# Which adds GpSimd does itself in the whole chunks of a two-layer interaction kernel, and where the halving and relu(c1) stand

## The chip, the cores and the metric

The kernel runs on the 8 cores of one Trainium2 chip. Every core takes 128 of the 1024 batch rows and works alone; nothing is exchanged between cores. The metric is the device time of the slowest core, in microseconds (us). Engine names in the profile: PE is TensorE (matmul; PEld its weight loads), DVE is VectorE, ACT is ScalarE, POOL is GpSimd, SP is SyncE, which here only issues DMAs.

## The reference

```python
e = stack([tbl_f[ids[:, f]] for f in range(32)], axis=1)      # [1024, 32 fields, 32 dims]
def cin(x0, filters):                                          # two layers, 128 channels each
    prev, outs = x0, []
    for W in filters:
        z = einsum('bhd,bmd->bhmd', x0, prev)                  # every pair (h, m) of fields and channels
        cur = relu(einsum('bpd,pn->bnd', z.reshape(b, h * m, d), W[0]))
        prev = cur
        outs.append(cur)
    return sum(concatenate(outs, axis=1), axis=-1)             # over the 32 dims
h = concatenate([cin(e, (filter_0, filter_1)), dense_ctx], axis=1)
y = relu(relu(h @ W_top1 + b_top1) @ W_top2 + b_top2) @ W_top3
```

The second layer is the large part: for each batch row, 32 fields times 128 channels of the first layer are contracted into 128 channels.

## The kernel before

A core's 128 batch rows go in 8 chunks (0 to 7) of 16 rows; 16 rows times 32 dims are 512 columns. Chunks 0 to 6 are called whole chunks; the last has an order of its own, which the change leaves alone.

**Second layer of a chunk.** It runs over 32 banks, 0 to 31. A bank is 4 fields (h to h+3) of one of 4 blocks of rows (k). For each bank TensorE does three matmuls (`fill`, lines 866 to 868) into one of 6 PSUM places that are used in turn (`ring`), so a bank's place comes free when the bank six before it has been read. The string `OWNER` says who reads: an "A" bank is multiplied by the embedding's columns on ScalarE and written to SBUF (`scale`, line 505); a "D" bank is multiplied and added up on VectorE by four instructions from PSUM (`mac`, line 667). Each whole chunk has 18 A banks and 14 D banks.

**Adding what ScalarE wrote.** The first A bank of each block starts the sums in `acc_pool`. The others go to one of six buffers (`scaled_t`, one of them in `w0_raw`), and two banks at a time are added into `acc_pool` from there: 7 adds a chunk, called the 1st to the 7th here (numbers 0 to 6 in the code). The 1st is ready when bank 9 is scaled, the 2nd at bank 12, then 15, 19, 23, 27 and 30. `DMA_ADDS` lists those that GpSimd issues as accumulating DMAs (line 380); the others it computes (line 382). GpSimd's queue is in order. An add waits for the add two before it, since both go to the same two blocks: for its landing if that was a DMA.

**Finishing a chunk**, during the next one. VectorE halves the sums (`halve`, line 680; it waits for the last two adds), GpSimd joins them with VectorE's own (line 389) and adds the two remaining parts to `c1` (line 395), together `finish`. ScalarE makes the high part of relu(c1) (`z1h`, line 439), VectorE the low one (`z1l`, line 673), and TensorE adds both to the row sums (`add_z1`).

**First layer of the chunk after**, beside all this. SyncE has written the gathered embeddings to DRAM scratch and loads them back spread out (`e4`, four `eshift`, two `e16`: 7 loads of 256 KB, lines 320 to 327). VectorE forms four products `prod` (line 611) and the 16-row product `p16`; ScalarE rounds them (`hi`, `x16`); VectorE takes the low parts (`lo`, line 617; `lo_16`, line 636); TensorE contracts them; ScalarE and VectorE make the parts `c0h` and `c0l` (line 642) of the result, with which TensorE's next chunk begins.

**Gathers.** GpSimd issues four indirect DMAs a chunk (line 348) for the chunk three ahead, at the adds that `POOL_GATHER` names. When all four have landed, SyncE writes the scratch and then loads.

All of this is one hand-written order: the tables of numbers at lines 75 to 82 say behind which bank each engine does what.

Of the kernel before, what the change touches and what calls it, by code (L numbers as in the profile page):

```python
# [46 lines left out]
LAST = CHUNKS - 1  # L47
# [24 lines left out]
OWNER_LAST = "AAADADAD" "ADADADAD" "AAADDAAD" "ADAADADD"  # L72


PE_TILE, PE_16, PE_Z1, PE_ECOL = (14, 16, 18, 20), 22, 28, 30
ACT_HI, ACT_16, ACT_ECOL, ACT_C0, ACT_KEEP, ACT_Z1 = (5, 7, 8, 11), 12, 31, 23, 27, 21
DVE_PROD, DVE_P16, DVE_LO, DVE_LO16 = (3, 5, 6, 8), 9, (10, 12, 13, 15), 16
DVE_HALVE, DVE_C0, DVE_Z0, DVE_Z1 = 15, 24, 29, 22
FIRST_LATE = 4
DMA_ADDS = (0, 1, 2, 3, 6)  # L80
POOL_GATHER = (0, 1, 2, 3)
POOL_FINISH, LAST_POOL_FINISH = (1, 1), (4, 5)

POOL_LO = [(0, 2), (0, 2)] + [()] * LAST

LAST_HALVE, LAST_Z1, LAST_Z1_LOW, LAST_Z1_ADD, LAST_ZT, LAST_TURN, LAST_KEEP = 11, 20, 22, 26, 27, 30, 31
# [46 lines left out]
ADDS_BEFORE = [sum(len(a) for a in ADDS[:c]) for c in range(CHUNKS + 1)]  # L133
BY_DMA = [ADDS_BEFORE[c] + j for c in range(LAST) for j in DMA_ADDS]
ADDED = [16 * sum(x % SUMS == at % SUMS for x in BY_DMA if x <= at) if at in BY_DMA
# [13 lines left out]
def build(nc, table, rows, w0, w1, consts, dense_t, wt1, wt2, wt3, bt2, scratch, out):  # L149
    with ExitStack() as ctx:  # L150
# [194 lines left out]
        def _(pool):  # L345
# [68 lines left out]
            for c in range(CHUNKS):  # L414
# [3 lines left out]
                for j in range(len(ADDS[c])):  # L418
                    add(c, j)
                    if c > 0:  # L420
                        for part in range(2):
                            if j == (POOL_FINISH if c < LAST else LAST_POOL_FINISH)[part]:
                                finish(c - 1, part)
                    for n, at in enumerate(POOL_GATHER):
                        if j == at and c + 3 < CHUNKS:
# [171 lines left out]
        def _(dve):  # L597
# [34 lines left out]
            def lo_16(r):  # L632

                cols = slice(*RUNS[r][1:])
                dve.wait_ge(x16_hi, r + 1)
                nc.vector.tensor_tensor(x16[F:2 * F, cols], p16[F:2 * F, cols], x16[F:2 * F, cols].bitcast(F32),
                                        ALU.subtract).then_inc(x16_ready, 1)

            def low_c0(r):
                c, cols = RUNS[r][0], slice(*RUNS[r][1:])  # L640
                dve.wait_ge(c0h_ready, r + 1)
                nc.vector.scalar_tensor_tensor(
                    out=c0l[:, c % 2, cols], in0=sums0(r), scalar=0.0, in1=c0h[:, c % 2, cols].bitcast(F32),
                    op0=ALU.max, op1=ALU.subtract).then_inc(c0l_ready, 1)
# [25 lines left out]
            def low_z1(c):  # L670

                dve.wait_ge(z1_hi, c + 1)
                nc.vector.scalar_tensor_tensor(out=z1l[:], in0=c1[:, c % 2], scalar=0.0, in1=z1h[:].bitcast(F32),  # L673
                                               op0=ALU.max, op1=ALU.subtract).then_inc(z1_ready, 1)

            def halve(c):
                for at in range(ADDS_BEFORE[c + 1] - 2, ADDS_BEFORE[c + 1]):
                    dve.wait_ge(dma_added[at % SUMS] if at in BY_DMA else pool_added, ADDED[at])
                s = acc_pool[:, c % 2]
                nc.vector.tensor_tensor(s[:, :, 0:2], s[:, :, 0:2], s[:, :, 2:4],  # L680
                                        ALU.add).then_inc(halved, 1)
# [14 lines left out]
            def iteration(c):  # L696
                late = FIRST_LATE if c == 0 else 0
                for i in range(BANKS1):
                    if c == 0 and i == 2:
                        low_c0(1)  # L700
                    if BANK[c][i][0] == "D":
                        mac(c, i)
                    if i == (DVE_HALVE if c < LAST else LAST_HALVE) and c > 0:
                        halve(c - 1)
                    if i == (DVE_Z1 if c < LAST else LAST_Z1_LOW) and c > 0:
                        low_z1(c - 1)
                    if c < LAST:
                        for item in range(TILES0):
                            if i == DVE_PROD[item] + late:
                                product(c + 2, item)  # L710
                        if i == DVE_P16 + late:
                            product_16(c + 2)
                        for item in range(TILES0):
                            if i == DVE_LO[item] + late and item not in POOL_LO[c + 2]:
                                sub(c + 2, item)
                        if i == DVE_LO16 + late:
                            lo_16(c + 2)
                        if i == DVE_C0 + late:
                            low_c0(c + 2)
                        if i == DVE_Z0 and c > 0:  # L720
                            sum_z0(c + 1)
                        if i == 0 and c == 1:
                            sum_z0(1)
                        for n, at in F1_AT.items():
                            if c == 0 and i == at + 2 and n not in F1_POOL:
                                low_f1(n)
                        if c == 0 and i == BANKS1 // 4 + 2:
                            sum_z0(0)
                    if c == LAST and i in LAST_FINISH:
                        finish_last(LAST_FINISH.index(i))  # L730
# [314 lines left out]
```

## Time and profile before

| | us |
|---|---|
| median of 3 runs | 248.36 (248.31 to 249.03) |
| the profiled execution, device time | 248.88 |
| its span on the slowest core (core 4) | 246.9 |
| spans of all cores | 243.3 to 246.9 |
| PE busy on the slowest core | 233.6 (95%) |
| DVE, ACT, POOL busy there | 219.5, 201.5, 155.2 |

The span is from a core's first to its last instruction; the device time of the execution is 2.0 us longer. The page of the profile gives busy times over the whole span, in which start, 7 whole chunks, the last chunk and the tail of dense layers are mixed, so the stretches of single chunks have to be read apart. A chunk is taken from the first matmul of its bank 0 to that of the next chunk; in what follows, +9.8 means 9.8 us after that start.

### The profile page before, as it was taken

Reading aid. Unit: us, or ns where it says so; the run is one execution under the profiler, and the core shown is the slowest. Engines: PE = TensorE matmul, PEld = TensorE weight load, DVE = VectorE, ACT = ScalarE, POOL = GpSimd, SP = SyncE. Lnnn points to the kernel's source line nnn. Section 1 sums busy time; section 2 is a strip of 40 time slices with the busy share of each in tenths; the row PEclk is TensorE's granted clock in tenths of the full one; section 3 lists DMA queues with packets and bytes.
Section 4 is the critical chain, followed back from the end, with each engine's and each line's share of the span. In section 5 each row is a group of like instructions: output and inputs, shape, how many; then the busy total and the mean of one; then the engine's idle time right before and its main releaser. Section 6 shows DMA issues by size and latency. Waiting matters only on the chain.

```text
span 246.8 us, 3840 instructions; the slowest of 8 cores (243.3 to 246.9 us)
## 1 busy us (share of the span) xinstructions
PE 233.6 (95%) x1021; PEld 183.8 (74%) x1021; DVE 219.5 (89%) x594; ACT 201.5 (82%) x679; POOL 155.2 (63%) x119
## 2 busy tenths in 40 slices
PE   7499979999999979999999999999999999999996
PEld 6277756888877658787777887788778887888675
DVE  1559799979998999989998999989998999789991
ACT  4247989799989687999979997999799979987901
POOL 3752865741694847873698459863728274979840
PEclk9979999999999999999999999999999999999999
DMA  4256976786789179557938594939691637930000
GB/s 102 49 128 173 242 159 120 147 236 142 90 269 201 45 149 254 141 109 150 265 89 167 108 263 104 192 76 260 130 192 25 109 50 141 270 73 0 0 3 0
DMA packets 19417, 33.45 MB, mean 136 GB/s; under 512 B 2242, under 2 KB 8900, under 8 KB 19396
## 3 DMA queue, kind: packets, MB, share of 16 engines
q0 software_dynamic: 7856, 15.21, 35.2%
q1 hardware_dynamic: 11396, 17.41, 23.0%
q10 hardware_dynamic: 144, 0.59, 0.8%
q8 instruction: 8, 0.13, 0.2%
q14 instruction: 13, 0.11, 0.1%
HBM read 17.61 MB, written 0.92 MB: 75 GB/s over the span
## 4 chain that ended last, share of the span: by engine, by line
PE 46%; DVE 8%; issue 2%; ACT 1%; DVEq 0%
PE ring L866 13%; PE ring L868 13%; PE ring L867 13%; DVE eshift L667 2%; DVE c L691 2%; PE acc L847 2%; DVE acc_dve L667 2%; PE acc L841 1%; PE acc L842 1%; DVE prod L611 1%; PE ring L965 1%; DVE z1l L673 0%; PE misc L815 0%; PE acc L851 0%; PE misc L813 0%
## 5 line engine op out<-in xcount | busy, mean ns | idle before, releaser
L667 DVE SCALAR_TENSOR_TENSOR acc_dve<-ring,ecol,acc_dve 128x128 f32<-128x128 f32 x392 | 107.5, 341 | 5.4 <-ACT acc_pool L505 2.6
L866 PE MATMUL ring<-f1l,c0h 128*128 128x512 f32 x256 | 102.7, 401 | 4.3 <-DVE f1l L746 2.0
L868 PE MATMUL ring<-f1h,c0l 128*128 128x512 f32 x256 | 100.9, 394 | 0.0
L867 PE MATMUL ring<-f1h,c0h 128*128 128x512 f32 x256 | 100.9, 394 | 0.0
L505 ACT ACTIVATE scaled_t<-ring,ecol 128x128 f32<-128x128 f32 x322 | 92.7, 418 | 7.7 <-PE ring L868 7.3
L866 PEld LDWEIGHTS ring<-f1l,c0h 128*128 128x128 f32 x256 | 48.1, 188 | 20.0 <-DVE acc_dve L667 4.5
L868 PEld LDWEIGHTS ring<-f1h,c0l 128*128 128x128 f32 x256 | 48.1, 188 | 11.2
L867 PEld LDWEIGHTS ring<-f1h,c0h 128*128 128x128 f32 x256 | 48.2, 188 | 10.3
L380 POOL DMA_DIRECT2D acc_pool<-scaled_t x30 | 31.2, 1051 | 29.9 <-ACT scaled_t L505 28.1
L348 POOL DMA_INDIRECT emb<-in_table,table_row x32 | 34.7, 1084 | 9.0 <-issue 7.9
L505 ACT ACTIVATE acc_pool<-ring,ecol 128x128 f32<-128x128 f32 x112 | 36.5, 399 | 0.0
L382 POOL TENSOR_TENSOR acc_pool<-acc_pool,scaled_t 128x1024 f32<-128x1024 f32 x11 | 27.2, 2468 | 9.1 <-DMA acc_pool<-scaled_t 8.0
L389 POOL TENSOR_TENSOR acc_pool<-acc_pool,acc_dve 128x1024 f32<-128x1024 f32 x7 | 18.7, 2668 | 10.7 <-DVE acc_pool L680 10.7
L461 ACT ACTIVATE hi<-prod 128x512 fp32r<-128x512 f32 (+1 forms) x36 | 21.4, 617 | 4.1 <-DVE prod L611 4.0
L611 DVE TENSOR_TENSOR prod<-eshift,e 128x512 f32<-128x512 f32 x28 | 24.2, 884 | 0.0
L617 DVE TENSOR_TENSOR lo<-prod,hi 128x512 fp32r<-128x512 f32 (+1 forms) x32 | 20.9, 657 | 0.1
L505 ACT ACTIVATE acc_dve<-ring,ecol 128x128 f32<-128x128 f32 x56 | 18.0, 386 | 2.8 <-PE ring L868 2.4
L505 ACT ACTIVATE w_raw<-ring,ecol 128x128 f32<-128x128 f32 x62 | 18.1, 406 | 2.6 <-PE ring L868 2.5
L667 DVE SCALAR_TENSOR_TENSOR eshift<-ring,ecol,eshift 128x128 f32<-128x128 f32 x56 | 15.2, 339 | 2.7 <-PE ring L868 1.8
L382 POOL TENSOR_TENSOR eshift<-eshift,scaled_t 128x512 f32<-128x512 f32 (+1 forms) x12 | 14.4, 1199 | 1.3
L841 PE MATMUL acc<-hi,f0l 128*128 128x512 f32 (+1 forms) x32 | 12.4, 391 | 0.4 <-ACT hi L461 0.4
L847 PE MATMUL acc<-lo,f0h 128*128 128x512 f32 (+1 forms) x32 | 12.1, 391 | 0.7 <-DVE lo L617 0.7
(120 smaller groups left out, 234.3 us busy)
## 6 DMA issues: line engine op xcount, KB each, us to landing
acc_pool<-scaled_t POOLq DMA_DIRECT2D x18, 512.0 KB, 5.4
eshift<-scratch SPq DMA_DIRECT2D x28, 256.0 KB, 5.6
e<-scratch SPq DMA_DIRECT2D x21, 256.0 KB, 4.9
acc_pool<-scaled_t POOLq DMA_DIRECT2D x12, 256.0 KB, 8.1
w_raw<-in_w SPq DMA_DIRECT2D x8, 256.0 KB, 5.7
acc_pool<-w_raw POOLq DMA_DIRECT2D x3, 512.0 KB, 5.2
scratch<-emb SPq DMA_DIRECT2D x14, 64.0 KB
w_raw<-in_wt SPq DMA_DIRECT2D x1, 768.0 KB
```

The costliest lines, as they stand in the source:

```text
L348: nc.gpsimd.indirect_dma_start(emb[:, c, j * D:(j + 1) * D], None, table, bass.IndirectOffsetOnAxis(ap=table_row[:, c, j:j + 1], axis=0)). ...
L380: nc.gpsimd.dma_start(s, more, accum_op=ALU.add).then_inc(dma_added[at % SUMS], 16)
L382: nc.gpsimd.tensor_tensor(s, s, more, ALU.add).then_inc(pool_added, 1)
L389: nc.gpsimd.tensor_tensor(s[:, :, 0:2], s[:, :, 0:2], acc_dve[:, c % 2], ALU.add).then_inc(joined, 1)
L461: nc.scalar.activation(hi[:, item, cols], prod[:, item, cols], ACT.Copy).then_inc(hi_ready, 1)
L505: one = nc.scalar.activation(into, ring[:, bank, x * N:(x + 1) * N], ACT.Copy, scale=ecol[:, c, k * F + h + x:k * F + h + x + 1])
L611: nc.vector.tensor_tensor(prod[:, item, cols], spread, e4[:, c % 2, cols], ALU.mult).then_inc(prod_ready, 1)
L617: nc.vector.tensor_tensor(lo[:, item, cols], prod[:, item, cols], hi[:, item, cols].bitcast(F32), ALU.subtract).then_inc(lo_ready, 1)
L667: nc.vector.scalar_tensor_tensor(out=acc, in0=t, scalar=e, in1=acc, op0=ALU.mult, op1=ALU.add).then_inc(mac_done, 1)
L866: pe.matmul(o, ch, f1l[:, h:h + HPB], start=True, stop=False)
L867: pe.matmul(o, ch, f1h[:, h:h + HPB], start=False, stop=False)
L868: pe.matmul(o, cl, f1h[:, h:h + HPB], start=False, stop=True).then_inc(filled, 1)
```

## The change

In whole chunks, GpSimd computes the 4th and 5th adds instead of the 5th and 6th, and issues the 6th by DMA instead of the 4th. The join of the chunk before stands behind the 3rd add in GpSimd's queue instead of behind the 2nd. The gathers stand behind the 1st, 3rd, 3rd and 7th adds instead of the first four. On VectorE, `lo_16` moves from bank 16 to 15, and the halving, still at bank 15, now comes after the low parts of that bank. The two parts of relu(c1) move to bank 24 on ScalarE (from 21) and VectorE (from 22), and their matmuls to bank 30 on TensorE (from 28). No instruction is added or dropped, and 5 of 7 adds go by DMA as before.

```diff
-PE_TILE, PE_16, PE_Z1, PE_ECOL = (14, 16, 18, 20), 22, 28, 30
-ACT_HI, ACT_16, ACT_ECOL, ACT_C0, ACT_KEEP, ACT_Z1 = (5, 7, 8, 11), 12, 31, 23, 27, 21
-DVE_PROD, DVE_P16, DVE_LO, DVE_LO16 = (3, 5, 6, 8), 9, (10, 12, 13, 15), 16
-DVE_HALVE, DVE_C0, DVE_Z0, DVE_Z1 = 15, 24, 29, 22
+PE_TILE, PE_16, PE_Z1, PE_ECOL = (14, 16, 18, 20), 22, 30, 30
+ACT_HI, ACT_16, ACT_ECOL, ACT_C0, ACT_KEEP, ACT_Z1 = (5, 7, 8, 11), 12, 31, 23, 27, 24
+DVE_PROD, DVE_P16, DVE_LO, DVE_LO16 = (3, 5, 6, 8), 9, (10, 12, 13, 15), 15
+DVE_HALVE, DVE_C0, DVE_Z0, DVE_Z1 = 15, 24, 29, 24
-DMA_ADDS = (0, 1, 2, 3, 6)
-POOL_GATHER = (0, 1, 2, 3)
-POOL_FINISH, LAST_POOL_FINISH = (1, 1), (4, 5)
+DMA_ADDS = (0, 1, 2, 5, 6)
+POOL_GATHER = (0, 2, 2, 6)
+POOL_FINISH, LAST_POOL_FINISH = (2, 2), (4, 5)
...
-                    if i == (DVE_HALVE if c < LAST else LAST_HALVE) and c > 0:
-                        halve(c - 1)
-                    if i == (DVE_Z1 if c < LAST else LAST_Z1_LOW) and c > 0:
-                        low_z1(c - 1)
                     if c < LAST:
...
                         if i == DVE_LO16 + late:
                             lo_16(c + 2)
+                    if i == (DVE_HALVE if c < LAST else LAST_HALVE) and c > 0:
+                        halve(c - 1)
+                    if i == (DVE_Z1 if c < LAST else LAST_Z1_LOW) and c > 0:
+                        low_z1(c - 1)
+                    if c < LAST:
                         if i == DVE_C0 + late:
                             low_c0(c + 2)
```

GpSimd's queue in chunk 2, before. L380 issues an add as DMA, L382 computes one, L348 is a gather, L389 the join, L395 the sum to `c1`; `w0_raw` holds the sixth buffer.

```order
L380 DMA acc_pool<-scaled_t 128x2x256
L348 DMA emb<-in_table,table_row 128x32
L380 DMA acc_pool<-scaled_t 128x2x256
L389 TENSOR_TENSOR acc_pool<-acc_pool,acc_dve 128x4x256
L395 TENSOR_TENSOR c1<-acc_pool 128x512
L348 DMA emb<-in_table,table_row 128x32
L380 DMA acc_pool<-scaled_t 128x1024
L348 DMA emb<-in_table,table_row 128x32
L380 DMA acc_pool<-w0_raw 128x1024
L348 DMA emb<-in_table,table_row 128x32
L382 TENSOR_TENSOR acc_pool<-acc_pool,scaled_t 128x1024 x2
L380 DMA acc_pool<-scaled_t 128x1024
```

The same queue in chunk 2, now.

```order
L380 DMA acc_pool<-scaled_t 128x2x256
L348 DMA emb<-in_table,table_row 128x32
L380 DMA acc_pool<-scaled_t 128x2x256
L380 DMA acc_pool<-scaled_t 128x1024
L389 TENSOR_TENSOR acc_pool<-acc_pool,acc_dve 128x4x256
L395 TENSOR_TENSOR c1<-acc_pool 128x512
L348 DMA emb<-in_table,table_row 128x32 x2
L382 TENSOR_TENSOR acc_pool<-acc_pool,w0_raw 128x1024
L382 TENSOR_TENSOR acc_pool<-acc_pool,scaled_t 128x1024
L380 DMA acc_pool<-scaled_t 128x1024 x2
L348 DMA emb<-in_table,table_row 128x32
```

The third add's DMA stands ahead of the join, the two computed adds behind it and two gathers, and the last two adds and the fourth gather behind those.

VectorE in chunk 2 from the third `lo` on, before. L617 is `lo`, L680 the halving, L636 `lo_16`, L667 the macs, L673 `z1l`, L642 `c0l`.

```order
L617 TENSOR_TENSOR lo<-prod,hi 128x512
L680 TENSOR_TENSOR acc_pool<-acc_pool 128x4x256
L617 TENSOR_TENSOR lo<-prod,hi 128x512
L667 SCALAR_TENSOR_TENSOR acc_dve<-ring,ecol,acc_dve 128x128 x4
L636 TENSOR_TENSOR x16<-p16,x16 32x512
L667 SCALAR_TENSOR_TENSOR acc_dve<-ring,ecol,acc_dve 128x128 x12
L673 SCALAR_TENSOR_TENSOR z1l<-c1,z1h 128x512
L667 SCALAR_TENSOR_TENSOR acc_dve<-ring,ecol,acc_dve 128x128 x4
L642 SCALAR_TENSOR_TENSOR c0l<-acc0,c0h 128x512
```

The same place now.

```order
L617 TENSOR_TENSOR lo<-prod,hi 128x512 x2
L636 TENSOR_TENSOR x16<-p16,x16 32x512
L680 TENSOR_TENSOR acc_pool<-acc_pool 128x4x256
L667 SCALAR_TENSOR_TENSOR acc_dve<-ring,ecol,acc_dve 128x128 x20
L673 SCALAR_TENSOR_TENSOR z1l<-c1,z1h 128x512
L642 SCALAR_TENSOR_TENSOR c0l<-acc0,c0h 128x512
```

The fourth `lo` and `lo_16` moved ahead of the halving, so between the halving and `z1l` only macs are left.

## Rows read from the trace of the kernel before

**Rows 1.** Span and mean granted clock of cores 0, 1 and 4.
```profile
core 0: 246.8 us, clock 0.993
core 1: 243.3 us, clock 0.993
core 4: 246.9 us, clock 0.986
```
**Rows 2.** Core 1, chunk 2: busy PE, PEld, DVE, ACT, POOL; clock; DMA share, GB/s.
```profile
77.99:103.81 25.82, 25.82 (x113) 20.74 (x112) 24.70 (x71) 23.55 (x83) 19.11 (x14) 1.00 0.72 160
```
**Rows 3.** Core 4, chunk 2, same columns.
```profile
75.93:105.50 29.57, 27.68 (x113) 21.83 (x112) 28.80 (x72) 24.03 (x83) 18.95 (x13) 0.94 0.68 149
```
**Rows 4.** Core 0, chunks 2 and 3, same columns.
```profile
77.27:106.26 28.99, 26.86 (x114) 20.39 (x113) 28.21 (x72) 24.00 (x83) 18.89 (x13) 1.00 0.65 150
106.26:132.85 26.59, 26.33 (x114) 20.57 (x113) 25.80 (x72) 23.90 (x83) 18.63 (x13) 1.00 0.68 157
```
**Rows 5.** PE in core 4, chunk 2: start, us, instruction, [idle before].
```profile
86.39 0.50 PE L866 MATMUL ring<-f1l,c0h 128*128 128x512 f32 x1 [1.89 <-DVE acc_dve L667]
```
**Rows 6.** DVE there: the first two products of the chunk.
```profile
80.40 4.90 DVE L611 TENSOR_TENSOR prod<-eshift,e 128x512 f32<-128x512 f32 x2
```
**Rows 7.** POOL there: the 5th and 6th adds of chunk 1.
```profile
79.54 2.40 POOL L382 TENSOR_TENSOR acc_pool<-acc_pool,w_raw 128x1024 f32<-128x1024 f32 x1 [3.99 <-DMA acc_pool<-scaled_t]
82.06 2.69 POOL L382 TENSOR_TENSOR acc_pool<-acc_pool,scaled_t 128x1024 f32<-128x1024 f32 x1
```
**Rows 8.** DVE in core 1, chunk 5 (from 155.48 to 181.29).
```profile
168.52 0.68 DVE L617 TENSOR_TENSOR lo<-prod,hi 128x512 fp32r<-128x512 f32 x1
...
170.86 1.11 DVE L667 SCALAR_TENSOR_TENSOR acc_dve<-ring,ecol,acc_dve 128x128 f32<-128x128 f32 x4
172.01 1.75 DVE L636 TENSOR_TENSOR x<-p,x 32x512 fp32r<-32x512 f32 x1
...
177.50 1.12 DVE L667 SCALAR_TENSOR_TENSOR acc_dve<-ring,ecol,acc_dve 128x128 f32<-128x128 f32 x4
178.54 0.68 DVE L642 SCALAR_TENSOR_TENSOR c0l<-acc,c0h 128x512 fp32r<-128x512 f32 x1
```
**Rows 9.** POOL in core 1, chunk 5: the join and the sum to c1.
```profile
170.49 2.72 POOL L389 TENSOR_TENSOR acc_pool<-acc_pool,acc_dve 128x1024 f32<-128x1024 f32 x1 [1.47 <-DVE acc_pool L680]
173.29 1.63 POOL L395 TENSOR_TENSOR c<-acc_pool 128x512 f32<-128x512 f32 x1
```
**Rows 10.** Core 1, chunk 2: 1st and 3rd adds by DMA, KB, us to landing.
```profile
acc_pool<-scaled_t POOLq DMA_DIRECT2D x1, 256.0 KB, 8.9
...
acc_pool<-scaled_t POOLq DMA_DIRECT2D x1, 512.0 KB, 4.7
```
**Rows 11.** Core 0, chunk 1: the 3rd add's issue; then the same two landings.
```profile
72.14 1.01 POOL L380 DMA_DIRECT2D acc_pool<-scaled_t  x1
...
acc_pool<-scaled_t POOLq DMA_DIRECT2D x1, 256.0 KB, 4.1
...
acc_pool<-scaled_t POOLq DMA_DIRECT2D x1, 512.0 KB, 8.4
```
**Rows 12.** SP in core 1, chunk 2: scratch writes, then the first load.
```profile
80.19 1.12 SPq L307 DMA_DIRECT2D scratch<-emb  x2
83.43 0.56 SPq L320 DMA_DIRECT2D e<-scratch  x1
```
**Rows 13.** SP in core 0, chunk 1 (from 51.31): the first load.
```profile
63.95 0.56 SPq L320 DMA_DIRECT2D e<-scratch  x1
```
**Rows 14.** POOL in core 1, chunk 2: first add's issue, fourth gather's, and its landing.
```profile
87.78 1.19 POOL L380 DMA_DIRECT2D acc_pool<-scaled_t  x1 [4.41 <-ACT scaled_t L505]
...
102.01 1.07 POOL L348 DMA_INDIRECT emb<-in_table,table_row  x1 [0.27 <-issue]
...
emb<-in_table,table_row POOLq DMA_INDIRECT x1, 4.0
```
**Rows 15.** DVE in core 1, chunk 0: low part of a second-layer weight group.
```profile
45.46 2.85 DVE L746 TENSOR_TENSOR f1l<-w_raw,f1h 128x512 fp32r<-128x512 f32 x1
```

## The prediction, made before the changed kernel ran

> **What bounds the kernel now.** I began with the spans of the cores. They differ by more than 3 us although every core does the same work: 243.3 us on core 1, 246.8 and 246.9 on cores 0 and 4 [rows 1]. The slowest core sets the time, so the question is what cores 0 and 4 lose. Next I read the busy times of single chunks. In chunk 2 of core 1, PE is busy for all of its 25.82 us [rows 2]: with 96 bank matmuls and those of the first layer back to back, that is the floor of a whole chunk, and nothing on another engine can shorten it. In core 4 the same chunk takes 29.57 us, with DVE busy for 28.80 of them [rows 3]; in core 0 it takes 28.99, and the next one 26.59 [rows 4]. The kernel is bound by PE, and each core adds stalls of its own to that.
>
> Then I followed the largest stall back in core 4. PE sits idle for 1.89 us until a mac of DVE frees a bank [rows 5]; the clock of that chunk is 0.94 [rows 3], some matmuls after this idle time having run at the lower of its two levels, so the stall costs twice. DVE is late because its first two products take 4.90 us [rows 6], where an instruction of that size takes 0.68 [rows 8]. In just this time GpSimd computes the 5th and 6th adds of the chunk before, from 79.54 to 84.75 [rows 7]; they are there because the 5th had waited 3.99 us for the DMA of the 3rd to land. A smaller case comes in every chunk from 1 to 6: `lo_16` takes 1.75 us beside the join, which runs from 170.49 to 173.21 [rows 8, 9]. Four macs, which read PSUM, take 1.11 us beside the join and 1.12 without it [rows 8]. So it is DVE's instructions with both inputs in SBUF that lose to GpSimd's, and macs do not.
>
> **The change part by part.**
>
> `lo_16` ahead of the halving: the join can't start before the halving is done, so the two no longer meet. That takes 1.75 - 0.68 = 1.07 us off DVE in each of six chunks [rows 8]. At the floor PE doesn't feel it (0 us); in a chunk with stalls it is lag that is gone. In return the halving, and with it the join, comes later by two instructions of 0.6 each (0.68 with their overlap [rows 8]): from 170.49 - 155.48 = +15.0 to +16.2 [rows 9].
>
> GpSimd's own adds a place earlier: with the join at +16.2 and the old durations of 2.72 and 1.63 [rows 9], `c1` is done at +20.6. Two gathers of some 1.3 us each (1.07 and 0.27 ahead [rows 14]) bring it to +23.2, two adds of 2.4 [rows 7] to +28.0, which is +2.2 in the next chunk. The first product starts at 80.40 - 75.93 = +4.5 [rows 3, 6]. So they no longer meet, with 2.3 us to spare, and the wait of rows 5 goes. Behind GpSimd's adds DVE has macs and the reduction of z0, one input each.
>
> The 6th add by DMA: two issues of about 1 us, at +2.2 and +3.2 of the next chunk. The halving waits for both at +15; even at the longest landing that I see, 8.9 us [rows 10], they land by +12.1. Cost 0; without that cover it would be the halving that waits.
>
> The third DMA ahead of the join adds a wait: it needs the 1st add, on the same blocks, to have landed, and behind it in GpSimd's queue stand the join, the sum to `c1`, the gathers and its own adds. The 1st is issued at 87.78 - 77.99 = +9.8 [rows 2, 14]. It landed after 8.9 us where SyncE's loads had begun at 83.43 - 77.99 = +5.4 [rows 2, 10, 12], and after 4.1 us where they began at 63.95 - 51.31 = +12.6 [rows 11, 13]. So the price runs from 0 (landed at +13.9, ahead of the join's +16.2) to 3.4 us (landed at +18.7, the issue of 0.9 behind it, the join at +19.6). Which end holds is set by the gathers. The fourth now comes behind the 7th add, at about +4.3. It lands after 4.0 us [rows 14], and from the scratch write to the first load are 83.43 - 80.19 = 3.2 us [rows 12]: the loads begin at +11.5. That is nearer to +12.6 than to +5.4, so I take 4.1 us and a cost of 0. It also holds itself up: a late join makes the next gathers, and so the loads, later still. The loads themselves have until the next chunk's products, at +30; in core 1 now they begin 25 us ahead of that, then 19 us ahead. Cost 0.
>
> relu(c1) at bank 24 on ACT and DVE, its matmuls at bank 30: `c1` now comes at +20.6 instead of 174.92 - 155.48 = +19.4 [rows 9], and the later place is behind it. `z1l` stands directly ahead of `c0l` then; the mac that was between them goes ahead. Cost 0, a small gain for ACT.
>
> Chunk 0 keeps its stalls. In core 1 a weight part there took 2.85 us on DVE, against an add of GpSimd [rows 15]. That add is the 5th, ready at bank 23 in both versions, so I leave it; with luck up to 2.2 us (2.85 - 0.68) go, and other cores may gain such a collision.
>
> **Sum.** Core 4 loses at least 29.57 - 25.82 = 3.75 us, down to 243.1 or less. Core 0 loses 3.17 + 0.77 = 3.94, to 242.9. Core 1 stays at 243.3 and becomes the slowest. The device time was 248.88 - 246.9 = 2.0 above the span, so 243.4 + 2.0 = **245.4 us**, against 248.88 of this execution. That execution is 0.5 above the median of the runs, 248.36, which I put down to the luck of such stalls; since core 1 has hardly any, I give the same 245.4 for the runs. By the bounds: 1 us less if core 1's chunk 0 gains too, 1 us more if chunk 1, whose loads begin earlier than in the others (its gathers stand in chunk 0), pays a part of the wait.
>
> **The rivals.**
>
> *The stalls stay, by a late 5th add* (the change doesn't do what it says). The 5th add waits for the 3rd to land, and the 3rd is now issued at about +15, in the midst of the loads. Beside loads the 3rd took 8.4 us in core 0 and without them 4.7 in core 1 [rows 10, 11]: from +15.2 that is +23.6, ahead of the +25.6 at which the 5th would start anyway. Against this stands the 1st add of core 1, which landed 18.7 - 5.4 = 13.3 us after the loads' start [rows 10, 12], as if it had waited for them to drain; from +11.5 that is +24.8, and the 3rd, larger, may be as late as in core 0 now, 72.14 + 8.4 - 51.31 = +29.2 [rows 11, 13]. Then its add reaches +5.8 of the next chunk and the first product waits 1.3 us. Core 0's chunk 3, where the stall was 26.59 - 25.82 = 0.77 [rows 2, 4], shows about what such a collision costs: 0.5 to 0.8 in five chunks, 2.5 to 4 us, 248 to 249 us in all.
>
> The Trainium skill, "DMA: Bandwidth & Descriptors", section "Queues, rings and completion order", says that each DMA engine takes turns between the queues that have work, a packet at a time. By that rule an add beside the loads gets half the turns and, by my estimate, takes about twice as long; 8.4 against 4.7 us agrees, 8.9 for the smaller 1st add does not quite. By the rule this rival falls away and the time is 245.4; by the row of 8.9 it is open, so I leave it a chance.
>
> *Slower, by the 1st add's landing.* If loads begin ahead of about +9 in the chunks after all, the 1st lands at +18.7 and the join starts at +19.6, 3.4 us later than reckoned. `c1` is then done at +24.0, `z1h` and `z1l`, about 0.65 each as the parts of that size in [rows 8], at +25.3, `c0l` at +25.9, the next four macs, 1.12 us [rows 8], at +27.0. PE wants their bank at +25.8, where it now has it at 178.54 + 0.68 + 1.12 - 155.48 = +24.9 [rows 8]. That is 1.2 us of stall in each of chunks 1 to 5, 6 us: 251.4. For it: in core 1 the loads begin that early now [rows 12]. Against it: they hang on the fourth gather, which the change moves by 5 us. It decides from the point where the fourth gather is issued before +2.
>
> *Half of it.* One chunk of the slowest core keeps a stall of 1 to 2 us, such as chunk 1 with its early loads: 246.4 to 247.4.
>
> **How the numbers follow.** A measurement of this kernel can tell about 0.3% from no change, here 247.6 to 249.1. Chances: forecast 0.58, half of it 0.12, late 5th add 0.16 (of which 0.04 ends faster, 0.09 within, 0.03 slower), late 1st add 0.14. Faster is 0.74, the same 0.09, slower 0.17. The range goes from 244.3 (core 1 gains too) to 248.4, which takes in the cheaper half of the late 5th add and leaves out its dearer half and the late 1st.
>
> **What would show it.** Right: chunks 1 to 6 near 25.8 us in every core, `lo_16` at 0.68 in all, products at 0.68, GpSimd's two adds ended by +3 of the next chunk, the 1st add landed before +15, and the loads at about +11.5. Wrong: a wait of GpSimd's third DMA for the 1st add, of ACT's `z1h` for `c1`, or products still longer than 1 us. If chunk 0 of the cores with late starts grows, the sum is off at that place alone.

## The result: slower by 9%

| | before | after |
|---|---|---|
| median, same chip | 248.72 (6 runs, 248.31 to 249.48) | 271.36 (6 runs, 270.24 to 275.26) |
| ratio, 95% interval | | 1.0897 (1.0864 to 1.093) |
| profiled execution, device time | 248.88 | 271.81 |
| span, slowest core | 246.9 (core 4) | 269.8 (core 3) |
| spans of all cores | 243.3 to 246.9 | 254.3 to 269.8 |

I had forecast 245.4 us, 244.3 to 248.4. In four of the runs further down (those without a ratio) TensorE had a lower granted clock, most of all in cores 4 to 7, also in the kernel before, which took 253.68 us there instead of 248.72; these runs are read by the chunks of single cores, and by their distance from 253.68.

Two of the expected gains are there. From the page of the profile after; the columns are busy time and mean ns of one, then the idle time before and its releaser:

```profile
PE 242.8 (90%) x1021; PEld 191.0 (71%) x1021; DVE 221.3 (82%) x594; ACT 199.7 (74%) x679; POOL 152.1 (56%) x119
...
L380 POOL DMA_DIRECT2D acc_pool<-scaled_t x29 | 30.5, 1077 | 73.3 <-ACT scaled_t L505 71.9
...
L673 DVE SCALAR_TENSOR_TENSOR z1l<-c,z1h 128x512 fp32r<-128x512 f32 x7 | 15.3, 2187 | 8.1 <-ACT z1h L439 7.4
...
L611 DVE TENSOR_TENSOR prod<-eshift,e 128x512 f32<-128x512 f32 x28 | 18.6, 685 | 0.0
...
L807 PE MATMUL acc<-fixed,emb 128*128 128x128 f32 x6 | 2.1, 354 | 14.2 <-ACT c L480 14.2
```

The products take 685 ns on the mean, none near the 4.90 us of two in [rows 6]. But `z1l`, 0.69 us of work, takes 2187 ns on the mean, and PE stands idle for 14.2 us ahead of six instructions of 128 columns. These are the transposes of a chunk's embedding at bank 30, which use a PSUM place that ScalarE must have read: the keeping of `c0`, line 480. The same core's chunks 0 to 6 (stretch; then length, and busy PE, PEld, DVE, ACT, POOL; clock; DMA share, GB/s), against [rows 2 to 4]:

```profile
18.95:50.74 31.79, 28.22 (x124) 21.74 (x124) 30.04 (x76) 26.45 (x89) 19.42 (x15) 1.00 0.75 198
50.74:82.46 31.72, 27.22 (x113) 21.58 (x114) 29.52 (x71) 24.32 (x84) 18.34 (x14) 0.93 0.63 142
82.46:113.95 31.49, 29.36 (x114) 23.55 (x113) 24.06 (x70) 23.60 (x81) 15.35 (x12) 0.85 0.51 115
113.95:146.11 32.16, 27.85 (x114) 22.07 (x113) 28.87 (x70) 23.47 (x81) 20.95 (x16) 0.92 0.67 146
146.11:177.06 30.95, 27.70 (x114) 22.07 (x113) 23.96 (x70) 22.82 (x79) 14.54 (x11) 0.94 0.51 118
177.06:204.64 27.58, 27.58 (x114) 21.95 (x113) 23.97 (x70) 23.47 (x83) 16.82 (x12) 0.94 0.63 145
204.64:230.61 25.97, 25.97 (x114) 20.80 (x113) 24.02 (x71) 23.36 (x83) 15.00 (x11) 1.00 0.45 86
```

Chunks 1 to 5 take 153.90 us together, 24.8 more than five times the floor of 25.82. Length less busy PE is 4.50, 2.13, 4.31, 3.25 and 0: that is the 14.2 us of idle time. The other 10.6 is PE busy for longer, at granted clocks of 0.85 to 0.94. Some 9 us of that, by an estimate, is the lower level of the clock behind the four stalls (3.4 to 6.1 us after each, in which PE does half as much). Another 1.4 or so falls in chunk 2 ahead of its stall: from 98.0 to 109.5 the granted clock was 0.81, and matmuls came every 0.26 us instead of 0.23; what brought that about the trace doesn't show. Outside of these chunks, the last chunk (read here and below from its first matmul to that of its bank 31) is 3.0 us longer in this core than before.

Long chunks come in two kinds, told apart by DVE: 29.52 and 28.87 us busy in chunks 1 and 3, but 24.06 and 23.96 in chunks 2 and 4.

**The first kind: `z1l` against GpSimd's own adds.** DVE in core 3, end of chunk 1 (50.74 to 82.46; start, us, instruction, idle before):

```profile
72.91 5.79 DVE L673 SCALAR_TENSOR_TENSOR z1l<-c,z1h 128x512 fp32r<-128x512 f32 x1 [0.36 <-issue]
78.62 0.68 DVE L642 SCALAR_TENSOR_TENSOR c0l<-acc,c0h 128x512 fp32r<-128x512 f32 x1
```

POOL there:

```profile
72.44 0.98 POOL L348 DMA_INDIRECT emb<-in_table,table_row  x1 [0.27 <-issue]
73.44 2.41 POOL L382 TENSOR_TENSOR acc_pool<-acc_pool,scaled_t 128x1024 f32<-128x1024 f32 x1
75.79 2.35 POOL L382 TENSOR_TENSOR acc_pool<-acc_pool,w_raw 128x1024 f32<-128x1024 f32 x1
```

ACT, then PE:

```profile
79.34 0.60 ACT L480 ACTIVATE c<-acc 128x512 f32<-128x512 f32 x1 [4.40 <-DVE c0l L642]
```

```profile
80.08 0.45 PE L807 MATMUL acc<-fixed,emb 128*128 128x128 f32 x1 [4.50 <-ACT c L480]
...
81.18 0.63 PE L867 MATMUL ring<-f1l,c0h 128*128 128x512 f32 x1
81.60 0.63 PE L868 MATMUL ring<-f1h,c0h 128*128 128x512 f32 x1
```

`z1l` starts 0.53 us ahead of the 4th add and ends at 78.70, half a us behind the 5th. Behind it stand `c0l`, the keeping of `c0`, and PE's transpose, each released by the one before. The matmuls after the idle time come every 0.42 us instead of 0.23, at a granted clock of 0.51, the lower level; that lasts to 84.99. Where the 4th add comes a little later, nothing happens. Core 4, chunk 4 (138.77 to 164.74), DVE and then POOL:

```profile
152.79 0.68 DVE L636 TENSOR_TENSOR x<-p,x 32x512 fp32r<-32x512 f32 x1
...
160.79 0.69 DVE L673 SCALAR_TENSOR_TENSOR z1l<-c,z1h 128x512 fp32r<-128x512 f32 x1 [0.36 <-ACT z1h L439]
```

```profile
154.33 0.87 POOL L380 DMA_DIRECT2D acc_pool<-scaled_t  x1 [1.59 <-DMA acc_pool<-scaled_t]
154.90 2.73 POOL L389 TENSOR_TENSOR acc_pool<-acc_pool,acc_dve 128x1024 f32<-128x1024 f32 x1
157.71 1.29 POOL L395 TENSOR_TENSOR c<-acc_pool 128x512 f32<-128x512 f32 x1
...
160.52 0.98 POOL L348 DMA_INDIRECT emb<-in_table,table_row  x1 [0.30 <-issue]
161.51 4.79 POOL L382 TENSOR_TENSOR acc_pool<-acc_pool,scaled_t 128x1024 f32<-128x1024 f32 x2
```

`lo_16` takes 0.68 us, against 1.75 in [rows 8], and the sum to `c1` 1.29 against 1.63 in [rows 9]. The third DMA has waited 1.59 us for the 1st add, so the join follows it without idle time; it starts at +16.1 as in other cores but takes 2.73 us instead of their 2.40, and the gathers end 0.3 us later. `z1l` ends at 161.48, the adds begin at 161.51, and the chunk takes 25.97 us. In chunks 1 to 4 of all cores, `z1l` was held in the 15 cases in which the 4th add began 0.29 to 0.62 us behind its start, and was through in time where it began 0.71 us behind it or later.

**The second kind: the join waits for the 1st add.** POOL in core 3, chunk 2 (82.46 to 113.95), SP there, and the landing of the 1st add (KB, us):

```profile
83.44 1.08 POOL L348 DMA_INDIRECT emb<-in_table,table_row  x1 [0.27 <-issue]
93.39 1.24 POOL L380 DMA_DIRECT2D acc_pool<-scaled_t  x1 [8.87 <-ACT scaled_t L505]
...
103.81 0.89 POOL L380 DMA_DIRECT2D acc_pool<-scaled_t  x1 [6.22 <-ACT scaled_t L505]
104.38 2.73 POOL L389 TENSOR_TENSOR acc_pool<-acc_pool,acc_dve 128x1024 f32<-128x1024 f32 x1
```

```profile
90.49 0.56 SPq L320 DMA_DIRECT2D e<-scratch  x1
```

```profile
acc_pool<-scaled_t POOLq DMA_DIRECT2D x1, 256.0 KB, 9.9
```

The long chunk ahead has put the fourth gather at 83.44 - 82.46 = +1.0 and the first load at +8.0. The 1st add lands at 93.39 + 9.9 = 103.3, and the third DMA goes out at 103.81. The row names ACT as its releaser, but ACT had long scaled those banks: of the two things waited for, it is the landing that fits. The join is at +21.9 instead of +16.2, and with `c1`, `z1h`, `z1l`, `c0l` and `c0` behind it the transpose at +29.4.

### The profile page after: what moved, and what is told of

Read it like the earlier page. It is cut to its first block and busy times, and to the rows that moved or that the text cites. A ratio compares the mean times of both kernels' runs of the same rounds, so it can differ in the third digit from the quotient of the medians.

```text
span 269.8 us, 3840 instructions; the slowest of 8 cores (254.3 to 269.8 us)
## 1 busy us (share of the span) xinstructions
PE 242.8 (90%) x1021; PEld 191.0 (71%) x1021; DVE 221.3 (82%) x594; ACT 199.7 (74%) x679; POOL 152.1 (56%) x119
## 5 line engine op out<-in xcount | busy, mean ns | idle before, releaser
L667 DVE SCALAR_TENSOR_TENSOR acc_dve<-ring,ecol,acc_dve 128x128 f32<-128x128 f32 x392 | 107.2, 345 | 17.5 <-PE ring L869 16.4
L867 PE MATMUL ring<-f1l,c0h 128*128 128x512 f32 x256 | 105.5, 412 | 5.7 <-DVE f1l L747 1.7
L868 PE MATMUL ring<-f1h,c0h 128*128 128x512 f32 x256 | 104.2, 407 | 0.0
L505 ACT ACTIVATE scaled_t<-ring,ecol 128x128 f32<-128x128 f32 x322 | 94.6, 458 | 12.7 <-PE ring L869 11.3
L869 PE MATMUL ring<-f1h,c0l 128*128 128x512 f32 x256 | 103.9, 406 | 0.0
L380 POOL DMA_DIRECT2D acc_pool<-scaled_t x29 | 30.5, 1077 | 73.3 <-ACT scaled_t L505 71.9
L867 PEld LDWEIGHTS ring<-f1l,c0h 128*128 128x128 f32 x256 | 50.6, 198 | 21.9 <-DVE f1l L747 2.6
L869 PEld LDWEIGHTS ring<-f1h,c0l 128*128 128x128 f32 x256 | 50.3, 196 | 11.7
L868 PEld LDWEIGHTS ring<-f1h,c0h 128*128 128x128 f32 x256 | 50.4, 197 | 11.3
L348 POOL DMA_INDIRECT emb<-in_table,table_row x32 | 35.8, 1118 | 8.0 <-issue 7.0
L382 POOL TENSOR_TENSOR acc_pool<-acc_pool,scaled_t 128x1024 f32<-128x1024 f32 x12 | 29.0, 2440 | 1.8 <-DMA acc_pool<-scaled_t 1.7
L505 ACT ACTIVATE acc_dve<-ring,ecol 128x128 f32<-128x128 f32 x56 | 17.7, 373 | 12.7 <-PE ring L869 12.1
L461 ACT ACTIVATE hi<-prod 128x512 fp32r<-128x512 f32 (+1 forms) x36 | 21.9, 651 | 0.8 <-issue 0.6
L673 DVE SCALAR_TENSOR_TENSOR z1l<-c,z1h 128x512 fp32r<-128x512 f32 x7 | 15.3, 2187 | 8.1 <-ACT z1h L439 7.4
L617 DVE TENSOR_TENSOR lo<-prod,hi 128x512 fp32r<-128x512 f32 (+1 forms) x32 | 20.7, 669 | 0.1
L389 POOL TENSOR_TENSOR acc_pool<-acc_pool,acc_dve 128x1024 f32<-128x1024 f32 x7 | 17.7, 2529 | 2.8 <-DVE acc_pool L680 2.8
L611 DVE TENSOR_TENSOR prod<-eshift,e 128x512 f32<-128x512 f32 x28 | 18.6, 685 | 0.0
L667 DVE SCALAR_TENSOR_TENSOR eshift<-ring,ecol,eshift 128x128 f32<-128x128 f32 x56 | 15.3, 341 | 3.0 <-PE ring L869 2.2
L382 POOL TENSOR_TENSOR eshift<-eshift,scaled_t 128x512 f32<-128x512 f32 (+1 forms) x12 | 14.1, 1173 | 2.7 <-ACT scaled_t L505 1.6
L807 PE MATMUL acc<-fixed,emb 128*128 128x128 f32 x6 | 2.1, 354 | 14.2 <-ACT c L480 14.2
```

The costliest lines, as they stand in the source:

```text
L348: nc.gpsimd.indirect_dma_start(emb[:, c, j * D:(j + 1) * D], None, table, bass.IndirectOffsetOnAxis(ap=table_row[:, c, j:j + 1], axis=0)). ...
L380: nc.gpsimd.dma_start(s, more, accum_op=ALU.add).then_inc(dma_added[at % SUMS], 16)
L382: nc.gpsimd.tensor_tensor(s, s, more, ALU.add).then_inc(pool_added, 1)
L389: nc.gpsimd.tensor_tensor(s[:, :, 0:2], s[:, :, 0:2], acc_dve[:, c % 2], ALU.add).then_inc(joined, 1)
L461: nc.scalar.activation(hi[:, item, cols], prod[:, item, cols], ACT.Copy).then_inc(hi_ready, 1)
L505: one = nc.scalar.activation(into, ring[:, bank, x * N:(x + 1) * N], ACT.Copy, scale=ecol[:, c, k * F + h + x:k * F + h + x + 1])
```

## The experiments

The theory after the result: (A) `z1l` in its new place meets GpSimd's adds, and PE is held at bank 30 through `c0l` and `c0`. (B) The 1st add's landing holds the join. Rivals: one of the other moves is to blame by itself.

**relu(c1) back at its old banks**, all else as changed (`ACT_Z1` goes back to 21 as well):

```diff
-PE_TILE, PE_16, PE_Z1, PE_ECOL = (14, 16, 18, 20), 22, 30, 30
+PE_TILE, PE_16, PE_Z1, PE_ECOL = (14, 16, 18, 20), 22, 28, 30
...
-DVE_HALVE, DVE_C0, DVE_Z0, DVE_Z1 = 15, 24, 29, 24
+DVE_HALVE, DVE_C0, DVE_Z0, DVE_Z1 = 15, 24, 29, 22
```

> The changed kernel with the parts of relu(c1) back at banks 21 (ACT) and 22 (DVE) and their matmuls at bank 28; all else as changed. Theory: z1l, whose two inputs lie in SBUF, stood at +22.0 to +22.2, just ahead of GpSimd's two adds at +22.4 to +27.1, and was held up by both (5.6 us), with c0l, c0 and TensorE's transpose at bank 30 behind it. Back at bank 22 it is over by about +21.7, so whole chunks take 26 us, the loads begin late enough for the 1st add, and the time is 245 to 247 us. Rival (the third DMA ahead of the join is the cause by itself): joins at +18 to +22 in about half the chunks as now, 258 us or more.

Measured: 249.1 us, 1.0019 of before (1.0 to 1.0037). The 22 us are gone, so the place of relu(c1) decides, and the other moves, taken together, are not to blame without it; what was left over is no gain, though, and the forecast of 245 to 247 was missed. Chunks 1 to 4 take 25.8 to 26.2 us in all cores, as forecast. Chunks 5 and 6, which have no gathers, take 26.4 in all cores: `z1l` meets the 4th add there, 2.2 us. And chunk 0 is longer: bank 0 of chunk 1 is reached at 52.1 us on the mean of the cores, in before at 50.4. DVE in core 1, chunk 0, and POOL there:

```profile
44.99 3.39 DVE L747 TENSOR_TENSOR f1l<-w_raw,f1h 128x512 fp32r<-128x512 f32 x1
```

```profile
43.04 4.78 POOL L382 TENSOR_TENSOR acc_pool<-acc_pool,scaled_t 128x1024 f32<-128x1024 f32 x2
```

Two adds of GpSimd in a row stand where [rows 15] had one. The last chunk is longer too, 23.3 to 24.7 us against 23.1.

**relu(c1) alone** in the kernel before, at banks 30, 24 and 24.

> The kernel before with relu(c1) alone moved (banks 24, 24, 30). Theory: GpSimd's own adds lie at +25 to +31 there, behind z1l at about +22.5, so z1l stays near 0.7 us and the time is 247 to 250 us. Rival (the later place is too late for c0l and the transpose whatever GpSimd does): chunks of 27 us and more, 255 us or more.

Measured: 248.79 us, 1.0021 (1.0001 to 1.0042). The place by itself costs nothing that matters; it needs GpSimd's adds beside it.

**DVE's order alone** (`lo_16`, then the halving) in the kernel before.

> The kernel before with VectorE's order alone changed: lo_16 at bank 15 and the halving behind it. Theory: lo_16 falls from 1.75 to 0.68 us, the join comes 1.2 us later, stalls of the unlucky cores shrink a little: 246 to 248 us. Rival (the later join is what costs): 250 us or more.

Measured: 249.78 us, 1.0046 (1.0015 to 1.0076), no gain. `lo_16` takes 0.68 us, as meant, but chunks 3 and 4 take 26.6 to 27.1 in every core. The old adds still meet the products (2.06 us for two, core 1, chunk 4), and with the later halving the join is at +17.2, `c1` at +21.0, `c0l` at +23.4 instead of +23.1 [rows 8]; PE waits for a `lo` at bank 14 and for the transpose in each chunk, and GpSimd's adds are late again in the next.

**The join behind the 2nd add** in the changed kernel, where no landing holds it:

```diff
-POOL_FINISH, LAST_POOL_FINISH = (2, 2), (4, 5)
+POOL_FINISH, LAST_POOL_FINISH = (1, 1), (4, 5)
```

> The changed kernel with the join behind the 2nd add again, so that the third DMA and two gathers stand between the sum to c1 and GpSimd's 4th add. Theory: the 4th add then begins at about +23.6, z1l at +22 is clear of it, and c1 no longer waits for the 1st add's landing: 245 to 248 us. Rival (GpSimd's adds a place earlier cost by themselves): 260 us or more.

Measured: 251.78 us, 1.014 (1.0107 to 1.0173). Chunks 1 to 3 are at 26.0 to 26.2: `z1l` is over there before the 4th add begins. Chunks 4 to 6 (26.0 to 28.0), chunk 0 (31.2 to 32.5) and the last (up to 25.4) keep the rest, so that the time is 3.8 us above the range.

**`c0l` ahead of `z1l`** in the changed kernel:

```diff
+                    if c < LAST and i == DVE_C0 + late:
+                        low_c0(c + 2)
                     if i == (DVE_Z1 if c < LAST else LAST_Z1_LOW) and c > 0:
                         low_z1(c - 1)
                     if c < LAST:
-                        if i == DVE_C0 + late:
-                            low_c0(c + 2)
```

> The changed kernel with `c0l` ahead of `z1l` on DVE, all else as it is. Theory (the loss is `z1l`, held up by GpSimd's adds, with `c0l`, the keeping of `c0` on ACT and the transpose at bank 30 queued behind it): the transpose no longer waits, the 4.5 us of PE idle at bank 30 and the low clock behind it go, and the whole chunks are 26 to 27 us; `z1l` itself is still held for 2 to 5 us, now with macs alone behind it. 248 to 254 us. Rival (the late join and `c1`, whatever stands behind `z1l`): `c0l` is not tied to `c1`, so a stall that stays would have to be at PE's matmuls of relu(c1); the chunks stay at 31 us and the time at 268 to 272.

Measured: 261.62 us, 7.9 above the kernel before, run beside it. Core 1, chunk 3, DVE and PE:

```profile
128.78 0.68 DVE L642 SCALAR_TENSOR_TENSOR c0l<-acc,c0h 128x512 fp32r<-128x512 f32 x1
129.38 5.45 DVE L673 SCALAR_TENSOR_TENSOR z1l<-c,z1h 128x512 fp32r<-128x512 f32 x1
```

```profile
134.88 0.41 PE L814 MATMUL misc<-z1h,rounded 128*28 128x512 f32 x1 [2.68 <-DVE z1l L673]
```

The transpose no longer waits; `z1l` is held as before. But the matmuls of relu(c1) stand at bank 30 as well, and now wait for `z1l` themselves, 2.68 us instead of 4.50. I had put only macs behind `z1l`; that is one reason why the time is 7.6 us above the range, and that the kernel before took 5 us more there is another. The chunks of the first kind take 28.8 to 30.1 us here, in place of 31 to 32.

**Half adds**: GpSimd's two computed adds of a whole chunk on half of the columns, which leaves half of these sums out of the result.

```diff
+                    if c < LAST:
+                        s, more = s[:, :, 0:2], more[:, :, 0:2]
```

> The changed kernel with GpSimd's two computed adds of every whole chunk on half of their columns (1.2 us each instead of 2.4), so that half of these sums is left out of the result. Theory (`z1l` ends when the two adds end): adds at +22.4 to +24.8, `z1l` some 2.8 us instead of 5.6, the transpose at +26.2 instead of +29.0, 1.6 us of stall instead of 4.5, and less of the low clock behind it; chunks of 27.5 to 28.5, 252 to 259 us in all. Rival (what holds `z1l` is not the adds but something that ends at +27 anyway, such as the loads or the DMA of the 6th add): 5.6 us as before, 268 to 272 us.

Measured: 253.25 us (3 runs, 253.24 to 265.81), no more than the kernel before, run beside it. Core 6, chunk 2, where the two halves follow each other, DVE and POOL:

```profile
99.62 3.47 DVE L675 SCALAR_TENSOR_TENSOR z1l<-c,z1h 128x512 fp32r<-128x512 f32 x1 [0.36 <-issue]
```

```profile
100.00 1.30 POOL L384 TENSOR_TENSOR acc_pool<-acc_pool,w_raw 128x512 f32<-128x512 f32 x1
101.25 1.29 POOL L384 TENSOR_TENSOR acc_pool<-acc_pool,scaled_t 128x512 f32<-128x512 f32 x1
```

`z1l` ends half a us behind the last add again, 3.47 us in all, and PE waits 2.18 instead of 4.50. The hold goes with the adds' length.

**A gather between the two adds**, `POOL_GATHER` (0, 2, 3, 6) for (0, 2, 2, 6) in the changed kernel:

> The changed kernel with the third gather between GpSimd's 4th and 5th adds instead of ahead of both: adds at about +21.2 to +23.6 and +24.9 to +27.3. Theory (`z1l` is held as long as GpSimd's adds follow each other without a break, and gets in where something else stands between them): `z1l`, which starts at +22.1, ends at about +24.3 after 2.2 us instead of 5.6, the transpose at +25.7, 1 us of stall, chunks of 26.5 to 27.5 where the 1st add lands in time; 252 to 260 us. Rival (it is held until the last of GpSimd's adds is over, whatever stands between): `z1l` to +27.9, the transpose at +29.2, 268 to 274 us.

Measured: 252.81 us (2 runs), 1.0166 (1.0115 to 1.0217). The 4th add begins ahead of `z1l` here. Core 1, chunk 2, DVE and POOL:

```profile
99.05 2.07 DVE L673 SCALAR_TENSOR_TENSOR z1l<-c,z1h 128x512 fp32r<-128x512 f32 x1 [0.36 <-ACT z1h L439]
```

```profile
98.14 2.42 POOL L382 TENSOR_TENSOR acc_pool<-acc_pool,w_raw 128x1024 f32<-128x1024 f32 x1
100.73 1.26 POOL L348 DMA_INDIRECT emb<-in_table,table_row  x1 [0.17 <-issue]
102.39 2.41 POOL L382 TENSOR_TENSOR acc_pool<-acc_pool,scaled_t 128x1024 f32<-128x1024 f32 x1 [0.40 <-DMA acc_pool<-scaled_t]
```

`z1l` is done half a us after the first add; it does not wait for the second. Chunks 2 to 4 take 26.8 us in every core: one number of a table takes back 18.5 of the 22.6 us.

**The fourth gather ahead of the adds**, `POOL_GATHER` (0, 2, 2, 2), which moves the adds clear of `z1l`:

> The changed kernel, relu(c1) at bank 24 as it is, but the fourth gather ahead of GpSimd's two computed adds instead of behind the 7th add. Theory (`z1l` is lost only where the 4th add starts before it ends, +22.7): with one gather more the 4th add starts at about +23.6, `z1l` takes 0.69 us, and the 4.5 us of idle at bank 30 are gone. In exchange the loads begin at about +4 of the next chunk, the 1st add lands at about +18.7 and GpSimd's third DMA waits for it: the join at +19.6, `c1` at +23.3, the transpose at +26, 1.4 us of stall in chunks 2 to 5; 250 to 256 us. Rival (relu(c1) at bank 24 is too late for PE by itself, whatever GpSimd does): 266 to 272 us.

Measured: 271.56 us, 17.9 above the kernel before, run beside it, and within the rival's range. Yet in chunks 1 to 4 `z1l` takes 0.69 us in every core, as the theory has it, and the run with relu(c1) alone had refuted the rival. (B) is what holds these chunks. Core 1, chunk 2 (82.07 to 112.00), POOL and PE:

```profile
102.15 0.87 POOL L380 DMA_DIRECT2D acc_pool<-scaled_t  x1 [6.09 <-DMA acc_pool<-scaled_t]
```

```profile
110.19 0.30 PE L807 MATMUL acc<-fixed,emb 128*128 128x128 f32 x1 [2.57 <-ACT c L480]
```

The 1st add lands after 9.7 us, the third DMA goes out at +20.1, `c1` is done at +24.8 where I had put +23.3, and PE waits 2.57 us for `c0`. The chunk takes 29.93, of which 27.36 is PE busy at a clock of 0.94. On the mean of all cores chunks 2 to 4 take 29.4 us, against 26.9 in the first of the next two runs, done beside this one, which has neither (A) nor (B) there; PE idles in them for 1.7 us on the mean, 3.2 at most. The rest of the time lost is in chunk 0 (33.2 to 34.2 us), in chunk 5, where `z1l` is held for 2.2 us besides, and in the last chunk. So (A), with 4.3 to 4.5 us of idle PE, and (B), with up to 3.4, each hold PE by themselves, by the same chain to bank 30; in the changed kernel they take turns.

**Old tables at the ends.** relu(c1) at its old banks, and in chunks 0, 5 and 6 `DMA_ADDS`, `POOL_GATHER` and `POOL_FINISH` as before the change; chunks 1 to 4 as changed. Run twice:

> relu(c1) back at banks 21, 22 and 28 as in the earlier run, and in chunks 0, 5 and 6 GpSimd's order as before the change (4th add by DMA, 5th and 6th computed, four gathers behind the first four adds); the new order stays in chunks 1 to 4, the new order on DVE everywhere. Theory (the 2 to 3 us that chunk 0 lost are computed adds of GpSimd against DVE's weight parts, the 0.5 us of chunks 5 and 6 the 4th add against `z1l`, the 0.5 to 1.6 us of the last chunk the sums that come later from chunk 6): chunk 0 back to 29.5 to 31, chunks 1 to 6 at 25.8 to 26.0, the last at 23.1; spans of 241 to 244, 244 to 246 us, 1 to 2% faster than before. Rival (chunk 0 and the last chunk are longer by the new order on DVE): the lengths of the earlier run stay, 248 to 250 us.

> The kernel with relu(c1) at its old banks and GpSimd's old order in chunks 0, 5 and 6, run again, since in its first run TensorE had a lower granted clock in every core, in the kernel before too. Theory: chunk 0 at 29.5 to 30.5 us, chunks 1 to 5 at 25.8 to 26.0, chunk 6 at 26.5 (its sum to c1 came at +21.2), the last at 23.1; 244 to 247 us, 0.5 to 2% faster than before. Rival (what the new order gains in chunks 1 to 4 is lost in other places whatever the ends do): 248 to 250 us, no difference.

Measured: 256.63 us the first time, 3 above the kernel before, run beside it, then 253.89 (6 runs, 250.56 to 256.39; the ratio of 1.0123, 1.0058 to 1.0187, is that of three of them): a miss both times. In the second run bank 0 of chunk 1 is reached at 50.2 us on the mean, the last chunk takes 23.1, and chunks 2 to 5 take 25.9 to 26.1 in seven cores. But chunk 1 takes 26.2 to 31.5 and chunk 6 28.3 to 29.3. In chunk 1 it is (B): chunk 0's old gathers let the loads begin early. In chunk 6 the 5th and 6th adds left over from chunk 5 meet the products, so that in core 4 the join is at +19.7.

**The ends by DMA**: the same, but chunks 5 and 6 with the new order and the 4th add by DMA as well, `DMA_ADDS` (0, 1, 2, 3, 5, 6).

> As the kernel with old tables at the ends, but in chunks 5 and 6 GpSimd's new order with the 4th add by DMA as well, so that it computes only the 5th there. Theory: no add of GpSimd runs while `z1l` does (+20.7 to +21.4) in chunks 5 and 6 or delays the join of the next chunk, so chunks 5 and 6 take 25.8 to 26.0 and the last chunk 23.1, 0.5 to 1 us less than with the old order there: 243.5 to 246.5 us. Rival (the 4th add's DMA lands late and holds up the 6th, and with it the halving): chunk 6 or 7 longer by 0.5 to 2 us, 246 to 249.

Measured: 250.8 us, 1.0068 (1.0036 to 1.0099), above both ranges. Chunks 2 to 6 take 25.9 to 26.0 in seven cores and at most 26.2 in the eighth. Chunk 1 still takes up to 30.5: in core 1 its third DMA goes out at +20.1, and PE idles for 4.1 us at the full clock, so (B) costs that with relu(c1) at its old banks as well. And the last chunk 23.5 to 25.0: the late DMAs of chunk 6 land there after 8.5 and 9.2 us in core 4.

**Old adds in chunks 0 and 6 alone** (and the join with them), with relu(c1) at its old banks, the gathers of the change everywhere and the 4th add by DMA too in chunk 5:

```diff
+OLD, END = (0, 6), (5,)
+DMA_ADDS = [(0, 1, 2, 3, 6) if c in OLD else (0, 1, 2, 3, 5, 6) if c in END else (0, 1, 2, 5, 6) for c in range(LAST)]
...
+POOL_FINISH, LAST_POOL_FINISH = [(1, 1) if c in OLD else (2, 2) for c in range(LAST)], (4, 5)
```

> relu(c1) at its old banks; GpSimd's old choice of adds and join in chunks 0 and 6 alone, the 4th add by DMA too in chunk 5, the gathers of the change everywhere (the fourth behind the 7th add). Theory: chunk 1 is no longer held up, since the fourth gather of chunk 0 and with it the loads come late again and the 1st add lands in time: 25.9 to 26.1 us instead of 27.6 to 30.5; chunks 2 to 5 at 25.9 as in the last run; chunk 6, with no computed add left over from chunk 5, at 25.9 to 26.2 instead of 28.3 to 29.2; the last chunk at 23.1; spans of 240.5 to 244, 243.5 to 246 us, 1 to 2% faster than before. Rival (the 5th and 6th adds of chunk 0, computed in chunk 1, collide with its products or hold up its first DMA): chunk 1 at 27 to 30 us, 247 to 250 us.

Measured: 245.71 us (6 runs, 245.33 to 246.86), 0.9888 of before (0.9857 to 0.9919). It beats both kernels, the one before by 1.1%. Its slowest core, chunks 1 to 3:

```profile
51.11:79.02 27.91, 26.77 (x113) 20.45 (x112) 26.32 (x71) 23.91 (x83) 17.75 (x13) 1.00 0.70 165
79.02:104.96 25.94, 25.94 (x113) 20.69 (x112) 23.87 (x70) 23.42 (x83) 17.92 (x14) 1.00 0.74 165
104.96:130.90 25.94, 25.94 (x113) 20.67 (x112) 23.87 (x70) 23.43 (x83) 18.50 (x14) 1.00 0.73 160
```

Chunks 2 to 6 take 25.85 to 26.1 in every core. What is left is chunk 1, 25.9 to 26.6 and 27.9 in this core, where a computed add left over from chunk 0 waits 6.49 us for a DMA and ends at +6.8, among the products.

## Why the prediction was wrong

**What held.** The floor of a whole chunk and the reading of core 4's stall did: with GpSimd's adds out of their way the products take 0.68 us, `lo_16` 0.68, and where neither (A) nor (B) strikes, as in chunks 1 to 4 with relu(c1) back at its old banks, a chunk takes 25.8 to 26.2 us. DVE's instructions with two inputs in SBUF lose to GpSimd's, and macs do not: that was the right rule. I applied it to the products and to `lo_16` and not to `z1l`, which has two such inputs as well.

**The step that failed** is "relu(c1) at bank 24 ... Cost 0, a small gain for ACT", with an earlier sentence, "Behind GpSimd's adds DVE has macs and the reduction of z0, one input each". `z1l` and `c0l` stand there too. I had checked the adds' end (+28.0) against the next products (+4.5), but not their beginning against what DVE does then. In the changed kernel `z1l` is due at +22.0 and the 4th add at +22.4 to +22.7. Instead of 0 it costs 4.3 to 4.5 us of idle PE, and then 2.4 more behind the stall shown above, by an estimate from 4.7 us in which matmuls came at half the pace. With relu(c1) at the old banks it is gone, and the old tables on GpSimd make the new banks harmless: it takes both.

**Sizes that were off.** The adds begin at +22.4, not +23.2, since the join takes 2.4 us, where POOL is idle ahead of it, and the sum to `c1` 1.3, instead of 2.72 and 1.63. I had carried the old durations of [rows 9] over; by +23.2 `z1l` would have been through. In core 4, chunk 4, where the join does take 2.73 us, it was. An error of 0.8 us that looked harmless decided the case.

**The 1st add's landing** had been priced at 0, and as a rival at 1.2 us a chunk, with "It decides from the point where the fourth gather is issued before +2". The point was near: behind a long chunk the gather falls at +1.0 and the rival is there, while in chunk 1 it falls at +1.6 and the join is on time. The loads tell it better: in the changed kernel, where they began by +9.5 the join came at +18.1 or later, and from +10.3 on it came by +17.7. The price was too low. I followed the delay only to a mac's bank; PE is held earlier and for longer by the transpose at bank 30, which `c1` reaches through `z1l`, `c0l` and `c0`: 2.1 and 3.3 us in chunks 2 and 4 of core 3, and 1.7 on the mean where all gathers stand ahead of the adds, with the lower clock behind it.

**Smaller steps.** The 6th add by DMA is free in the whole chunks; the DMAs of chunk 6 land late enough to lengthen the last chunk, which is back at 23.1 us with the old adds in chunk 6. The later halving, which the sum has at nothing, is free only once GpSimd's adds are off the products: with DVE's order alone, chunks 3 and 4 were left at 26.6 or more in every core. "Chunk 0 keeps its stalls" fell too: with two adds in a row there, bank 0 of chunk 1 comes 1.6 us later. And the sum puts core 1 at 243.4 where [rows 1] has 243.3, which changes nothing.

The version that keeps `z1l` clear of the adds and the landing out of chunk 1 takes 245.71, near the 245.4 of the sum. But it is another kernel, with relu(c1) at its old banks and tables of their own in chunks 0, 5 and 6, so that is luck and not a proof of the sum.

## What to carry to other kernels

When an engine's work is moved, write down both ends of its new interval and lay it against every instruction of the neighbour that can lose to it, with durations as they will be, not as they were. Then follow what is queued behind the loser to the first thing PE waits for, and price that; here an elementwise step of 0.69 us was three steps ahead of a transpose. Two changes that are each harmless alone can cost 9% together, so undo one at a time.

## What the runs showed of the hardware

- Being first did not save `z1l`: begun 0.53 us ahead of GpSimd's add by the records, it ended half a us behind the second of two. The Trainium skill, "SBUF — State Buffer", section "SBUF: two separate sides", says that of a VectorE instruction with two SBUF inputs and a GpSimd instruction that reads SBUF the one that starts first has the shared ports for its whole length. Here the measurement differs, by the recorded starts, and it decides; when `z1l` and the add began to read the records don't show.
- Behind two adds back to back, `z1l` mostly got in only after both: in 13 of the 15 cases of the changed kernel, and also begun in the midst of the 4th add (101.86 in core 5, chunk 2, with `c0l` first: 4.49 us, past the end of the 5th). With a gather between them it got in. It got in after the first add, too, in core 0, chunk 1 of the changed kernel, where the 5th came 0.05 us behind the end of the 4th (3.59 us in all), and in core 5, chunk 1, where it came 0.62 us behind it; in core 6, chunk 1, with `c0l` first, with no such gap (3.15 us); and in chunk 6 with relu(c1) at the old banks, where the 5th follows at once (2.2 us). What makes that difference stays open; no run here tells it.
- A DMA that adds 256 KB took 9.7 and 9.9 us beside the loads; it took 3.6 in chunk 6 of the changed kernel, which has no loads, and 4.1 where they began late [rows 11, 13]: more than twice as long.
